# Scattering the answers of the last quad of expert tiles one by one

## The edit

The number of tiles in use goes into a third column of `lst` and so into a third row of `table`. The Pool loads this number in place of that of the quads. In each half turn it scatters four tiles without a further test where the half is full, and otherwise tests its first three slots one by one. SP loads the number of tiles behind its loop, waits for each slot for as many scatters as that slot had, and also waits for `y_ready` of all tiles of the quads in use, since tiles that are no longer scattered are still computed in the space that SP's reads overwrite. All other engines keep to whole quads.

```diff
-        lst = sb("lst", [P, 2])
+        lst = sb("lst", [P, 3])
...
-        table = sb("table", [2, P], I32)
+        table = sb("table", [3, P], I32)
...
+        def tiles_in_use(eng):
+            return eng.value_load(table[2:3, 0:1], min_val=REST_CAP // 2, max_val=EARLY + REST_CAP)
+
...
+            tiles = tiles_in_use(sp)
             for s in range(SLOTS):
-                sp.wait_ge(y_out[s], ((quads + (1 if s < QUAD else 0)) // 2) * 16)
+                sp.wait_ge(y_out[s], ((tiles + (SLOTS - 1 - s)) // SLOTS) * 16)
+            sp.wait_ge(y_ready, quads * QUAD + DEEP)
...
             pool.wait_ge(table_ready, 1)
-            quads = quads_in_use(pool)
+            tiles = tiles_in_use(pool)
             with pool.Fori(1, OCTETS) as turn:
                 for half in range(2):
-                    with pool.If(turn * 2 + half < quads):
+                    with pool.If(turn * SLOTS + (half * QUAD + QUAD - 1) < tiles):
                         for s in range(half * QUAD, half * QUAD + QUAD):
                             scatter_answers(turn, s)
+                    with pool.If(turn * SLOTS + (half * QUAD + QUAD - 1) >= tiles):
+                        for s in range(half * QUAD, half * QUAD + QUAD - 1):
+                            with pool.If(turn * SLOTS + s < tiles):
+                                scatter_answers(turn, s)
...
                 v.tensor_copy(lst[:, 1:2], q_i[:, 1:2])
+                v.tensor_scalar(lst[:, 2:3], total, float(EARLY), None, ALU.add)
...
-                v.tensor_copy(table[:], last_ps[0:2, 0:P]).then_inc(table_ready, 1)
+                v.tensor_copy(table[:], last_ps[0:3, 0:P]).then_inc(table_ready, 1)
...
-                    nc.tensor.transpose(last_ps[0:2, 0:P], lst[:], ident[:])
+                    nc.tensor.transpose(last_ps[0:3, 0:P], lst[:], ident[:])
```

## What the kernel has to compute

```python
x = x + gnn(layernorm(x), adj, kernel, bias, beta)
x = x + ffn(layernorm(x))

def gnn(x, adj, kernel, bias, beta):
    scale = 1 / (sum(adj, axis=1) + beta)
    return scale[:, None] * (adj @ x + beta[:, None] * x) @ kernel + bias

def ffn(x, Wr, br, W1, b1, W2, b2):            # 64 experts, 128 -> 256 -> 128
    top_logits, top_idx = top_k(x @ Wr + br, 2)
    gates = softmax(top_logits)
    out = 0
    for e in range(64):
        out += gate_of(e) * (relu(x @ W1[e] + b1[e]) @ W2[e] + b2[e])
    return out
```

## Where the time went without the edit

| what | us |
|---|---|
| median of 3 runs | 395.08 (394.89 to 398.58) |
| profiled execution | 396.82 |
| its span | 395.0 |
| Pool busy in it | 220.9 (56%) |
| TensorE busy | 341.3 (86%) |
| VectorE busy | 301.6 (76%) |
| ScalarE busy | 166.0 (42%) |
| scatters of answers, L588, x92 | 90.4 busy, 983 ns each |

### One profiled run, no edit

One profiled execution on the slowest core, in us unless ns is written; L12 is line 12 of the kernel. 1 busy time (PEld: TensorE's weight loads), 2 busy tenths in 40 slices (PEclk: granted clock), 3 DMA queues, 4 the chain that ended last, 5 costly groups with the idle time before them and its releaser, 6 DMA issues.

```text
span 395.0 us, 8459 instructions
## 1 busy us (share of the span) xinstructions
PE 341.3 (86%) x2076; PEld 282.6 (72%) x2076; DVE 301.6 (76%) x923; ACT 166.0 (42%) x267; POOL 220.9 (56%) x221
## 2 busy tenths in 40 slices
PE   4999898998999999999998976997999999999100
PEld 1446685885886868868787965886999999999100
DVE  3879779879799899898994746975777777767067
ACT  2575565646764865648622212111222122212063
POOL 4360002048887848668574754566677777777500
PEclk9899999999999999999999996999999999999655
DMA  8999999998996979969965182787999999995097
GB/s 307 361 425 386 347 425 381 375 428 321 424 383 247 420 283 362 401 247 416 386 267 216 44 259 80 217 243 231 308 289 306 298 312 280 298 280 165 25 371 267
DMA packets 45625, 119.28 MB, mean 302 GB/s; under 512 B 7705, under 2 KB 19630, under 8 KB 37410
## 3 DMA queue, kind: packets, MB, share of 16 engines
q1 hardware_dynamic: 29090, 97.21, 66.2%
q10 hardware_dynamic: 11520, 13.26, 11.2%
q0 software_dynamic: 4992, 8.54, 5.9%
HBM read 104.02 MB, written 16.78 MB: 306 GB/s over the span
## 4 chain that ended last, share of the span: by engine, by line
PE 44%; DVE 29%; DMA 14%; ACT 8%; issue 3%; SPq 1%; POOLq 0%; DVEq 0%; POOL 0%; ACTq 0%
DVE adj_low L769 14%; PE bank L1064 10%; PE bank L1186 10%; DMA adj_ring<-adj_t 8%; PE bank_pair L1200 5%; PE bank L1200 5%; ACT adj_high L640 4%; ACT payload L655 3%; PE bank L1180 3%; PE bank_pair L1197 3%; PE bank L1197 2%; PE bank L1082 2%; DVE x_sb L1002 2%; DMA expert_answers<-adj_ring,ans 2%; DMA x_sb<-x 2%
## 5 line engine op out<-in xcount | busy, mean ns | idle before, releaser
L769 DVE TENSOR_TENSOR adj_low<-adj_ring,adj_high 128x2048 fp32r<-128x2048 f32 x47 | 106.9, 2286 | 15.7 <-ACT adj_high L640 15.2
L580 POOL DMA_INDIRECT dispatched_rows<-payload,slot x64 | 91.5, 1430 | 48.0 <-DMA dispatched_rows<-pad_rows 17.9
L640 ACT CAST adj_high<-adj_ring 128x2048 fp32r<-128x2048 f32 x47 | 89.5, 1906 | 53.8 <-DMA adj_ring<-adj_t 32.7
L588 POOL DMA_INDIRECT expert_answers<-adj_ring,ans x92 | 90.4, 983 | 37.8 <-ACT adj_ring L698 19.7
L1078 PE MATMUL bank<-adj_high,z_hi 128*128 128x512 f32 (+1 forms) x200 | 79.5, 401 | 0.7 <-ACT adj_high L640 0.7
L1079 PE MATMUL bank<-adj_high,z_lo 128*128 128x512 f32 (+1 forms) x200 | 74.7, 378 | 0.0
L1064 PE MATMUL bank<-adj_ring,z_sb 128*128 128x128 f32 (+2 forms) x240 | 64.7, 421 | 4.3 <-DVE z_sb L755 4.3
L966 DVE TENSOR_SCALAR adj_ring<-bank,adj_ring 128x128 f32<-128x128 f32 x184 | 56.0, 345 | 12.8 <-PE bank L1186 10.5
L1186 PE MATMUL bank<-xt_sb,adj_ring 128*128 128x128 f32 x368 | 57.2, 279 | 0.2 <-DVE xt_sb L956 0.2
L1064 PEld LDWEIGHTS bank<-adj_ring,z_sb 128*128 128x128 f32 x240 | 36.5, 194 | 25.4 <-issue 23.5
L1082 PE MATMUL bank<-adj_low,z_hi 128*128 128x512 f32 (+1 forms) x200 | 50.7, 378 | 0.2 <-DVE adj_low L769 0.2
(11 more groups left out here) (154 smaller groups left out, 419.9 us busy)
## 6 DMA issues: line engine op xcount, KB each, us to landing
adj_ring<-adj_t SPq DMA_DIRECT2D x64, 1024.0 KB, 9.0
adj_ring<-w_pack SPq DMA_DIRECT2D x52, 257.5 KB
adj_ring<-w_pack ACTq DMA_DIRECT2D x40, 257.5 KB
dispatched_rows<-pad_rows SPq DMA_DIRECT2D x8, 528.0 KB, 11.4
adj_ring<-expert_answers SPq DMA_DIRECT2D x8, 512.0 KB, 6.9
adj_ring<-dispatched_rows SPq DMA_DIRECT2D x52, 66.0 KB
adj_ring<-dispatched_rows ACTq DMA_DIRECT2D x40, 66.0 KB
out<-x_sb SPq DMA_DIRECT2D x8, 256.0 KB, 4.4
```

The lines of the kernel that those rows point to most:

```text
L580: pool.indirect_dma_start(rows, bass.IndirectOffsetOnAxis(ap=slot[:, b, t, k:k + 1], axis=0), payload[:, b, t, k, :], None).then_inc(scatt ...
L588: pool.indirect_dma_start(y_tok, bass.IndirectOffsetOnAxis(ap=ans[:, s:s + 1], axis=0), y_sb[:, s, :], None, bounds_check=N * K - 1, oob_i ...
L640: nc.scalar.copy(high[:, m % PARTS], adj_sb[:, slot_of(g, k)]).then_inc(hi_ready, 1)
L769: v.tensor_tensor(low[:, m % PARTS], adj_sb[:, slot_of(g, k)], high[:, m % PARTS].bitcast(F32), ALU.subtract).then_inc(lo_ready, 1)
```

## Timing with the edit

Run time went down by 0.72%.

The changed kernel takes 393.89 us (median of 20 runs, 390.86 to 397.08) beside 396.69 us for the kernel before, timed again with it (394.89 to 398.69): a ratio of 0.9928, with a 95% interval of 0.9909 to 0.9947, or 2.9 us (2.1 to 3.6). Timed twice more later, it stood at 0.9952 (0.9922 to 0.9983) and 0.9954 (0.9930 to 0.9977). The forecast was 1.8 us and less than 1%; the gain is there and within 1%.

What follows compares the result with a forecast made beforehand. The Pool's queue of scatters, 1.288 us each, was taken to bound the tail. -2.52 (scatters) + 0.65 (SP's waits) + 0.07 (third column) = -1.80 us, from 395.08 to 393.3 us; range 391.9 to 395.8, 8 in 10 or a little more.

Steps and rivals of the forecast that it cites:

- Two scatters fewer: Pool's tail: two padding scatters dropped, last scatter 2.57 us earlier, gain at the landing 2.52 us.
- The landing: Last scatter, now carrying data: lands 2.2 us after its start, bounded by 2.15 and 2.5.
- SP's waits: Behind the last landing: seven numbers, 1.0 us to first read instead of 0.35, loss 0.65; rival eating the gain 13%.
- The tests in the loop: Pool's sequencer: second test per half, about 0.2 us each, hidden because it runs ahead; cost nothing.
- The third column: VectorE's making of the list: one more 128x1 instruction, between nothing and 0.15 us, taken as 0.07.
- The empty turns: Pool's loop end: 2.47 us a turn, covered by 2.5 us; rival that the Pool ends last 9%.
- the two readings of the DRAIN: Pool's end: DRAIN begins afresh after the loop, ending at 390.3, or is bound to the last scatter, over long before.
- fetch of instructions: Pool's longer loop: possible 1.3 us fetch in each of seven turns, ending at 399.9; within the 9% Pool rival.
- The sum: Whole kernel: -2.52 + 0.65 + 0.07 = -1.80 us, giving a median of 393.3 us.

Runs made afterwards that it cites:

- The registers: Changed kernel with SP's eight numbers moved into real registers when its loop is left, before the waits: ratio 0.9912 (0.9877 to 0.9946).
- six more turns: Changed kernel with the Pool's loop run to turn 23 in place of 17, empty turns only: ratio 1.0157, 404.17 us in four runs.
- the pair of profiles: First profiles of the kernel before and the changed kernel, no further edit: the changed one's span of 390.7 us is 4.3 us under that of before.

## Review

### Why the prediction was right

**Two scatters fewer: right.** From the start of the unbroken run on, all steps in the first profile have their old length and the last scatter is the 90th; 2 x 1.288 us. The landing takes 2.21 us, as taken (2.2). That this makes the gain is shown by the count rounded up to 92, which has all of the change but the two scatters, and no gain, to within 0.9 us.

**SP's waits: right in kind, the term a little too dear.** Seven numbers do stand behind the landing, but each takes 0.073 us and 0.045 to the next, 0.118 in place of the 0.14 that two older ones of 0.09 us suggested. Landing to read is 0.82 to 0.84 us in three profiles, not 1.0: a loss of 0.48 us in place of 0.65. The registers show it from the other side: 0.12 us are left when the numbers are ready.

**The tests in the loop: right,** but for the 0.2 us that the step leaves open. The sequencer still deals with the last tile at 363.0 us, four microseconds before the engine begins it at 367.0.

**The third column: right**, 0.06 us in place of 0.07 on VectorE. Whether all of it reaches the end is below what the timings can tell.

**The empty turns: right that they are covered**, with 2.28 us a turn instead of 2.47 and a cover of 3.7 us instead of 2.5. Of the two readings of the DRAIN the dear one holds, that it begins afresh; the prediction had noted ScalarE's DRAIN as speaking for the other. The price was 8.08 us, and only six more turns made it visible. With 14 scatter bodies in the loop a turn of ten tests costs less than the 2.47 us reckoned without any fetch of instructions, so no such fetch is paid in each turn. The packets say the same: the page of the changed kernel has as many of kind instruction as that of before, and so has the kernel with six turns more; none of them lies between 300 and 370 us:

```profile
q8 instruction: 10, 0.16, 0.2%
q14 instruction: 13, 0.11, 0.1%
```

The Trainium skill, "Runtime: NRT & Kernel Launch", section Instruction fetch mechanics, says that a taken branch to a target outside the two pages held forces a fetch. By that rule the longer loop still fits the pages; no run here shows one that does not.

**The sum**: 2.57 - 0.06 - 0.48 - 0.06 = 1.97 us beside 1.80. The two later timings, 1.9 and 1.8 us by their ratios, are there; the first gives 2.9, and its interval, 2.1 to 3.6, holds neither. Weighted by their intervals the three give 2.3 us, 1.8 to 2.9 (an estimate from the three), which holds the sum. What lies between may be chance of the series, as in the pair of profiles, where 2.3 us of 4.3 are: the two scatters and SP's waits give 2.57 - 0.06 - 0.48 = 2.0, and both together are the whole. That the change has some further effect of a few tenths is not excluded by any timing.

That the time itself, 393.89 us, came within 0.6 of the forecast 393.3 is in part luck. The forecast started from 395.08 us, a median of three runs, and 20 runs of the same kernel have 396.69, 1.6 us more; the first timing showed 1.1 us more gain than was forecast, and the two largely cancel.

### What to carry to other kernels

When one engine's queue sets the tail, the work to leave out is the padding in that queue alone, priced by its step; but look at what stands between the last landing and the next transfer, since a wait with a computed number pays for the number after the event unless it was put into a register before. Count the empty turns of a loop that runs to its worst case, and the DRAIN behind them, as a second end of the kernel. And before a difference between two profiles is ascribed to a change, take a second profile of the old kernel: here it alone moved by 4.2 us (395.0 to 390.8).

### What the runs showed of the hardware that was not expected

An indirect DMA whose rows are all out of bounds costs the Pool the same 0.98 us and the same step as one that moves its rows, and takes 2.15 us to land in place of 2.21: skipping the rows saves nothing of the Pool's time. The Pool's DRAIN lasts 8.1 to 8.5 us from where its loop is left, and 8.1 us even 25 us after its last scatter. ScalarE's DRAIN (1.3 us) is only as long as its last work, beside which it runs, and TensorE's, reached after its work, takes 0.008 us. A number made lazily at its wait takes 0.118 us each, behind the event; made together in advance, eight of them took five instructions of 0.2 us.
